# Two cross-attention layers on one core: weight means on TensorE, an earlier third batch, row tiles set apart, and a later normalisation in layer 0

### Which function is being tuned?

```python
# layer 0: 16 heads of 32, E = 512, feed-forward 4 * E
qn, kn, vn = (_layer_norm(a, ln1_g, ln1_b) for a in (x, ctx, ctx))     # eps 1e-5
Q, K, V = heads(qn @ wq + bq), heads(kn @ wk + bk), heads(vn @ wv + bv)
attn = softmax(Q @ K.T / sqrt(32))
x = x + merge(attn @ V) @ wo + bo
y = gelu(_layer_norm(x, ln2_g, ln2_b) @ w1 + b1, approximate=False) @ w2 + b2
x = x + y
# layer 1: 16 heads of 64, no norm ahead of it
qh, kh, vh = heads(x @ Wq), heads(ctx @ Wk), heads(ctx @ Wv)
w = softmax(qh / sqrt(64) @ kh.T - 2.0)
out = merge(w @ vh) @ Wfc + x
out = (out - mean) * rsqrt(var + 1e-6) * gamma + beta
```

### What does the change do?

- Opening: each weight's column mean comes from four float32 matmuls of the loaded weight with a matrix made of the gain, in place of ScalarE's scaling, GpSimd's sums and one matmul. The value bias comes from four such matmuls too. The third context batch's tiles and four extra rooms for context tiles let loads be issued ahead of the stores of the queries.
- Batch 0's queries go from SBUF straight to their place (`first_queries`); the two last value projections are put among the first maxima, behind the queries. `rstd` is turned by VectorE and stored in rows of 32.
- In the query projection ScalarE makes the high part and VectorE copies the turned context.
- Steps of layer 0: `normalise` stands half a group later in GpSimd's order, and the output's split and turn stand at slots 10, 12 and 14 in place of 7, 8 and 9.
- Behind the last projections: row tiles start at slots 0, 6, 12, 18, 21 in place of 0, 6, 12, 18, 24, with more slots between their steps; scaling and shift are one operation on VectorE in place of one on ScalarE and one on GpSimd; the second next weight is split in the last projecting step.
- In `mlp_up` the two last row tiles' steps stand 1 to 4 places later.

```diff
-        side = {0: 0, 2: 1, 5: 2, 9: 3, 13: 4, 17: 5, 21: 6}
+        side = {0: 0, 2: 1, 6: 2, 10: 3, 14: 4, 18: 5, 22: 6}
         nth = lambda T: T - EARLY + 1
-        sum_at, norm_at, low_at, turn_at = ({u + 2 * i: T for i, T in enumerate(late)} for u in (4, 5, 6, 8))
+        sum_at, norm_at, low_at, turn_at = ({u + 2 * i: T for i, T in enumerate(late)} for u in (5, 7, 9, 12))
...
-        self.var_t = 17
+        self.var_t, self.row_t = 17, 20
...
-        self.out_t = 9
+        self.out_hi_t, self.out_lo_t, self.out_t = (10, 12, 14) if layer == 0 else (7, 8, 9)
...
-        self.next = [11, 12, 13, 14] if layer == 0 else [4, 5, 10, 11]
-        self.row_acc, self.row_sum, self.row_scale, self.row_add, self.row_hi, self.row_lo, self.row_turn = 1, 4, 5, 6, 7, 8, 9
+        self.next = [5, 6, 7, 8, 14, 15, 16, 17] if layer == 0 else [4, 5, 10, 11]
+        self.row_bias = [14, 16, 18, 20, 22]
+        self.row_base = [0, 6, 12, 18, 21]
+        self.row_acc, self.row_sum, self.row_pow, self.row_final, self.row_hi, self.row_lo, self.row_turn = 1, 4, 5, 7, 8, 11, 13
         self.units = B if layer == 0 else 2 * B
...
+            first_c = [kscaled[:, i, :E] for i in range(KT - NCB)] + [f32_at(v_room, 2 * E * i, E) for i in range(KT - NCB)]
+            gain_mean = o32[:].rearrange("p (k n) -> p k n", n=P)
+            bias_spread = pv_sb[:].rearrange("p i h c -> p (i h c)")[:, :E].rearrange("p (k n) -> p k n", n=P)
...
-            qT = p_room[:, :2 * ET * ROWS].rearrange("p (a m n r) -> p a m n r", a=2, m=ET, n=2)
+            qT = k_room[:, :2 * ET * ROWS].rearrange("p (a m n r) -> p a m n r", a=2, m=ET, n=2)
...
             def store_rstd(b):
-                sp.wait_ge(rstd_made, b + 1)
-                sp.dma_start(rstd_d[b].rearrange("(t p) -> p t", p=P), rstd[:, b % 2, :], allow_slow_non_contiguous=True).then_inc(rstd_stored, 16)
+                sp.wait_ge(rstd_turned_made, b + 1)
+                for i in range(P // 32):
+                    sp.dma_start(rstd_d[b].rearrange("(t i p) -> i t p", p=32, i=P // 32)[i],
+                                 rstd_turned[32 * i:32 * i + KT, b % 2, :]).then_inc(rstd_stored, 16)
...
+            def first_queries(tiles):
+
+                sp.wait_ge(q_lo_made, 2 * tiles.stop)
+                for j in range(HPT):
+                    heads = slice(HPT * tiles.start + j, HPT * tiles.stop, HPT)
+                    for row, a in enumerate((0, 0, 1)):
+                        sp.dma_start(qstack[0][DK * row:DK * row + DK, 0, heads, :],
+                                     qT[DK * j:DK * j + DK, a, tiles, 0, :SQ]).then_inc(q_first[min(tiles.start, 1)], 16)
+
...
+                        sp.wait_ge(proj_freed, NPROJ * (u - 1) + 8)
+                        sp.dma_start(bo_row, mid_vectors[0].partition_broadcast(P)).then_inc(bo_loaded, 16)
+                        sp.wait_ge(c_lo_made, KT * B)
+                        sp.wait_ge(stats_made, KT * B)
+                        load_next_weight(1)
...
                 store_rstd(0)
                 load_rrow(0)
+                for t in range(NCB):
+                    load_ctx_tile(1, t)
                 store_ctxT(0)
-                for t in range(4):
+                sp.wait_ge(w_centred, ET)
+                sp.wait_ge(b_summed, 1)
+                for t in range(NCB, KT):
                     load_ctx_tile(1, t)
                 for i in range(2):
                     stack_k(0, 0, i)
+                first_queries(slice(0, 1))
+                for t in range(NCB):
+                    load_ctx_tile(2, t)
+                store_rstd(1)
+                load_rrow(1)
+                first_queries(slice(1, QM))
                 for m in range(QM):
                     store_queries(m)
-                    if m == 1:
-                        load_ctx_tile(1, 4)
-                        load_ctx_tile(1, 5)
-                store_rstd(1)
                 queries_stored()
-                load_q(0, 0, 0)
-                load_rrow(1)
+                place_onehot([1])
...
             def weight_mean(n):
-                pe.wait_ge(w_summed, n + 1)
-                pe.matmul(p_mean[n], ones_mean[:], w_sum, start=True, stop=True).then_inc(mean_ready, 1)
+                pe.wait_ge(gain_made, ET)
+                pe.wait_ge(w_loaded[n], 16)
+                for k in range(ET):
+                    last = pe.matmul(p_mean[n], gain_mean[:, k, :], w32[n][:, k], start=(k == 0), stop=(k == ET - 1))
+                last.then_inc(mean_ready, 1)
+
+            def value_bias():
+                pe.wait_ge(gain_spread, ET)
+                pe.wait_ge(w_centred, 2 * ET)
+                for k in range(ET):
+                    last = pe.matmul(p_max[:, 0, :], bias_spread[:, k, :], w32[1][:, k], start=(k == 0), stop=(k == ET - 1))
...
                 weight_mean(1)
+                weight_mean(2)
                 pe.wait_ge(w_lo_made, ET)
                 project(0, 0, 0, 0)
                 project(0, 0, 0, 1)
                 bias_col_sum(0, 0)
-                weight_mean(2)
                 for a in range(2, 8):
                     project(0, 0, 0, a)
-                pe.wait_ge(b_summed, 2)
-                pe.wait_ge(w_centred, 2 * ET)
-                pe.matmul(p_max[:, 0, :], ones_mean[:], b_sum, start=True, stop=True).then_inc(bias_ready, 1)
+                value_bias()
                 pe.wait_ge(w_lo_made, 2 * ET)
                 project(0, 0, 0, 8)
                 project(0, 0, 0, 9)
                 turn(KT)
                 project(0, 0, 0, 10)
                 turn(KT + 1)
+                bias_col_sum(1, 1)
                 project(0, 0, 0, 11)
-                turn(KT + 2)
-                turn(KT + 3)
-                project(0, 0, 0, 12)
-                turn(KT + 4)
-                bias_col_sum(2, 1)
-                project(0, 0, 0, 13)
-                turn(KT + 5)
-                turn(KT + 6)
+                for i in range(KT + 2, KT + RT):
+                    turn(i)
                 pe.wait_ge(turn_copied, KT + RT)
                 pe.wait_ge(w_lo_made, 3 * ET)
                 pe.wait_ge(bqs_made, 1)
@@ -1271,10 +1317,11 @@
                     ctx_transposes(1, u - 2)
...
             pe.wait_ge(q_made, 2 * QM)
             if layer == 0:
-                for a in range(NEARLY, NPROJ):
+                pe.wait_ge(vb_made, 1)
+                for hh, a in enumerate(range(NEARLY, NPROJ)):
                     project(0, 0, 0, a)
-                pe.wait_ge(vb_made, 1)
-                for hh in range(HG):
+                    max_scores(0, 0, 0, hh)
+                for hh in range(NPROJ - NEARLY, HG):
                     max_scores(0, 0, 0, hh)
                 max_transposes(0, 1, NG - 1)
...
-            def row_scale(T):
-                z, r = mid_z[T % 2], RROWS[T]
-                act.wait_ge(mid_rstd_made, T + 1)
-                act.wait_ge(mid_centred, T + 1)
-                act.activation(z[:r], z[:r], ACT.Identity, scale=mid_rstd[:r, T:T + 1]).then_inc(mid_scaled, 1)
...
-                if layer == 0 and u >= 3:
-                    ctx_copy(1, u - 3)
-                if layer == 0 and 1 <= u < KT + 1:
-                    ctx_hi(1, u - 1)
+                if layer == 0:
+                    act.wait_ge(q_made, u + 1)
+                    act.copy(q_rows(0, u // 2)[:, u % 2], p32[:, u % 3, :]).then_inc(q_hi_made, 1)
+                    if u < KT:
+                        ctx_hi(1, u)
...
+            def turn_rstd(b):
+                dve.wait_ge(rstd_made, b + 1)
+                if b >= 2:
+                    dve.wait_ge(rstd_stored, 16 * (P // 32) * (b - 1))
+                dve.transpose(rstd_turned[:, b % 2, :], rstd[:, b % 2, :]).then_inc(rstd_turned_made, 1)
...
+            def row_final(T):
+                z, r = mid_z[T % 2], RROWS[T]
+                dve.wait_ge(mid_centred, T + 1)
+                dve.wait_ge(mid_rstd_made, T + 1)
+                dve.wait_ge(b2_loaded, 16)
+                dve.scalar_tensor_tensor(z[:r], z[:r], mid_rstd[:r, T:T + 1], b2_row[:r], ALU.mult, ALU.add).then_inc(mid_normed, 1)
...
             def centre(n, k):
                 dve.wait_ge(mean_ready, n + 1)
-                dve.tensor_tensor(wg[n % 2][:, k], wg[n % 2][:, k], p_mean[n], ALU.subtract).then_inc(w_centred, 1)
+                dve.scalar_tensor_tensor(wg[n % 2][:, k], w32[n][:, k], g_scaled[:, k:k + 1], p_mean[n], ALU.mult, ALU.subtract).then_inc(w_centred, 1)
 
...
-                    if t == PV_T + HG - 1:
+                    if layer == 0 and t == PV_T:
+                        if g < 2 and outs:
+                            normalise(s - 2, NG - 2 + g)
+                        if g >= 2 and has_scores:
+                            normalise(s - 1, g - 2)
+                    if layer == 1 and t == PV_T + HG - 1:
                         if g == 0 and outs:
                             normalise(s - 2, NG - 1)
                         if g > 0 and has_scores:
```

(67 more changed lines are left out.)

247 lines of the change are left out of this document (116 added, 131 removed).

### Where does the old version spend its time?

The page is one execution under the profiler, slowest core; times in us unless marked ns, Lnnn a source line. Parts: engine busy times, 40 slices in busy tenths (PEclk is TensorE's granted clock), DMA queues, the critical chain, the costliest instruction groups (busy, mean ns, idle before and its releaser), DMA issues. The chain is left out here.

```text
span 1560.5 us, 31363 instructions
## 1 busy us (share of the span) xinstructions
PE 1389.2 (89%) x12780; PEld 874.8 (56%) x12780; DVE 870.5 (56%) x1550; ACT 698.5 (45%) x1334; POOL 499.6 (32%) x521
## 2 busy tenths in 40 slices
PE   4774998898899866899999999999999999999996
PEld 2442566565566543454455666666666666666664
DVE  5753777677676662752443445545455555455564
ACT  5342566566565644431222444444444444444431
POOL 4701575566566665201000121121121221211223
PEclk9996999999999967899999999999999999999999
DMA  6325443443433402413244232323232233323320
GB/s 191 109 63 111 90 119 100 97 113 99 96 109 108 123 21 74 172 34 105 93 151 88 66 102 61 104 66 100 44 76 76 54 105 66 100 62 93 93 70 29
DMA packets 125708, 141.73 MB, mean 91 GB/s; under 512 B 57341, under 2 KB 99837, under 8 KB 123517
## 3 DMA queue, kind: packets, MB, share of 16 engines
q1 hardware_dynamic: 125565, 139.73, 33.8%
HBM read 63.82 MB, written 22.18 MB: 55 GB/s over the span
## 5 line engine op out<-in xcount | busy, mean ns | idle before, releaser
L1537 DVE TENSOR_REDUCE attn_nmax<-attn_p_max 100x1 f32<-100x722 f32 x256 | 231.8, 906 | 200.7 <-PE attn_p_max L1028 198.2
L744 POOL TENSOR_TENSOR attn_probs<-kernel_w_first,attn_probs 128x400 f16<-128x400 f32 x96 | 90.7, 945 | 673.7 <-ACT attn_probs L1311 673.7
L1011 PE MATMUL attn_p_proj<-kv_w_v,attn_ctxT 128*128 128x512 f16 (+1 forms) x1152 | 264.3, 379 | 0.0
L1006 PE MATMUL attn_p_proj<-attn_ctxT,kv_w_k 128*128 128x361 f16 x1536 | 249.1, 317 | 4.1 <-DVE attn_knat L1570 3.5
L1301 ACT ACTIVATE kernel_w_first<-attn_p_sc,attn_score_bias 128x400 f32<-128x400 f32 x192 | 113.7, 592 | 307.7 <-PE attn_p_sc L1057 307.7
L744 POOL TENSOR_TENSOR attn_probs<-attn_p,attn_probs 128x400 f16<-128x400 f32 x192 | 196.1, 1030 | 172.1 <-ACT attn_probs L1311 169.6
L1006 PEld LDWEIGHTS attn_p_proj<-attn_ctxT,kv_w_k 128*128 128x128 f16 x1536 | 144.6, 97 | 88.6 <-DVE attn_knat L1570 9.7
L1301 ACT ACTIVATE attn_p<-attn_p_sc 128x400 f32<-128x400 f32 x192 | 96.5, 502 | 182.2 <-PE attn_p_sc L1053 172.9
L1011 PEld LDWEIGHTS attn_p_proj<-kv_w_v,attn_ctxT 128*128 128x128 f16 (+1 forms) x1152 | 110.4, 101 | 111.0
L1011 PE MATMUL attn_p_proj<-l_w_v,attn_ctxT 128*128 128x512 f16 (+1 forms) x576 | 139.9, 395 | 0.2 <-DVE attn_kscaled L1566 0.2
L1006 PE MATMUL attn_p_proj<-attn_ctxT,kernel_w_first 128*128 128x361 f16 x768 | 132.0, 324 | 2.3 <-DVE attn_kscaled L1566 2.0
(11 more groups left out here) (227 smaller groups left out, 2625.6 us busy)
## 6 DMA issues: line engine op xcount, KB each, us to landing
kv_w<-attn_knat SPq DMA_DIRECT2D x128, 180.5 KB, 3.3
attn_kstack<-attn_knat SPq DMA_DIRECT2D x192, 90.2 KB, 2.2
ctx_turned<-attn_ctxT SPq DMA_DIRECT2D x8, 1444.0 KB, 8.3
attn_ctxT<-ctx_turned SPq DMA_DIRECT2D x8, 1444.0 KB, 8.2
attn_kstack_b<-attn_knat SPq DMA_DIRECT2D x64, 180.5 KB, 3.5
attn_c<-in_ctx_dram SPq DMA_DIRECT2D x40, 256.0 KB, 2.9
kv_w_v<-in_L_xattn_w_dram SPq DMA_DIRECT2D x7, 1024.0 KB, 5.4
q_parts<-attn_probs SPq DMA_DIRECT2D x16, 200.0 KB, 2.4
```

What stands on the lines that cost most here:

```text
L744: eng.tensor_tensor(probs[:r, g % 2, 1, t, :HG * SQ], p32[:r, t % 3, :], probs[:r, g % 2, 0, t, :HG * SQ], ALU.subtract).then_inc(p_lo_mad ...
L1006: last = pe.matmul(bank[:, :HALF], w_k[:, wa, k, c0 + m * P:c0 + (m + 1) * P], ctxT[:, cpar, ca, k, n * HALF:(n + 1) * HALF], **flags)
L1011: last = pe.matmul(bank[:r, :], ctxT[:, cpar, ca, k, P * t:P * t + r], w_v[:, wa, k, c0:c0 + E], **flags)
L1537: dve.tensor_reduce(nmax[:SQ, hh:hh + 1], p_max[:SQ, :, :HALF], AX.XY, ALU.max, negate=True).then_inc(max_made, 1)
```

### What were the times without the change?

| | |
|---|---|
| time, median of three | 1561.96 us (1559.64 to 1565.10) |
| the profiled execution | 1562.31 us, span 1560.5 us |
| TensorE (PE) busy | 1389.2 us, 89% of the span |
| VectorE (DVE) busy | 870.5 us, 56% |
| ScalarE (ACT) busy | 698.5 us, 45% |
| GpSimd (POOL) busy | 499.6 us, 32% |
| mean granted TensorE clock | 0.959 of full speed |

### Faster or slower?

The kernel now needs 2.6% less time.

The changed kernel takes 1520.73 us (median of four, 1517.76 to 1521.79) beside 1561.2 us for the kernel before in the same series. The ratio is 0.974, with a 95% interval from 0.9719 to 0.9761, or 40.5 us. The forecast was 1525 us.

The account below looks back on a forecast made before the run. TensorE, busy 89% of the span, was taken to lose mostly in the opening and at layer 0's end; 29 + 6 + 3 + 2 us make 40, less 3 for stores: 37 us, so 1525 us, range 1508 to 1542.

Parts of the forecast that it names:

- Straight queries: Opening: batch 0's queries no longer go out and come back, which takes away TensorE's wait of 17.2 us.
- Moved value projections: Opening: two value projections moved into the gap behind batch 0's queries bring about 5 us of work forward.
- overlap of the maxima: Opening: maxima that ran by themselves behind the value projections overlap them and save about 3 us.
- Context copies: Opening: VectorE copying the turned context saves perhaps 4 us of the 8.4 us TensorE waited for ScalarE's copies.
- Means on TensorE: Opening: waits of 13.3 us and most of 3.6 go, twelve more float32 blocks come; net gain 2 to 4 us.
- Opening 29 us: Opening as a whole: means, straight queries, moved projections, overlapped maxima and context copies together give about 29 us.
- Later normalisation: Steady steps: it frees GpSimd ahead of the products with the values; 2 us in all.
- End of layer 0: End of layer 0: shorter row chain, wider slots and earlier weight split return about 6 us of TensorE's waits.
- Feed-forward rows: Feed-forward stage: its later row tiles return about 3 us.
- The stores' backlog: Stores of the queries still fill the one DMA queue and may hold up batch 1's keys; 3 us taken off.
- the slow outcome: Backlog and third batch's loads stall first steps over 40 us, means at lower clock: about 1570 us; slower, chance 0.03.

### Why the time fell within the forecast range, and which steps were wrong

**The main cause.** Nearly half of the gain is the way of batch 0's queries at the end of the opening and what stood on the DMA queue ahead of them. The kernel before stored the queries to device memory and loaded them back, and ahead of that load it stored a part that the forecast did not speak of, the layer norm's 768 reciprocal deviations, as elements of 4 bytes. With both put back into the changed kernel it took 1542.9 us; by the ratios that is 19.5 of the 40.5 us gained. With the queries' round trip alone put back it took 1524.2 us, 2 us more than the changed kernel, so with the round trip there the store costs the other 17. Of these, 10.2 us lie in the profiles between the first query projection and the first step, and 4.6 ahead of that projection, where the first batch's deviations are stored close behind the third weight's load. Storing the deviations in rows of 32 alone, with nothing else of the kernel before changed, gave 1552.3 us in place of 1563.6: batch 0's load landed after 4.0 us and not 12.4, and TensorE's wait for it fell from 17.2 to 8.9 us. No run puts the store alone back while the queries go straight; there no load of queries stands behind it. The other pieces that runs isolate are the later normalisation (10 us), the later row tiles of the feed-forward stage (7), the means (4) and the order of the context copies (3).

The Trainium skill, "DMA: Bandwidth & Descriptors", section "Rules for kernel authors", says that a last dimension which isn't contiguous becomes one descriptor for each element. The trace agrees in effect: the load that waits for the store was issued 9.7 us behind a store of 3 KB in the kernel before, and 2.2 us behind it with rows of 32.

**Straight queries (batch 0's, from SBUF to their place) take away 17.2 us: the wait went, but only half of it was theirs.** The forecast put the whole wait down to the way of the queries through device memory. With only the deviations' store changed, 8.3 of the 17.2 us went away; the other 8.9 are the round trip's. With the round trip put back into the changed kernel TensorE waited 7.5 us and the first attention step began 11.5 us later, yet the time rose by only 2 us (6.0 between the two profiled spans). The straight queries alone in the kernel before took the wait away and still made it 7.5 us slower (1571.9 us): VectorE then waited 19.6 us in the first step for the third batch's context tiles, queued behind the queries' stores and the single-element store. Straight queries, rows of 32 and an earlier third batch together gave 1555.6 us, a gain of 7 us where the rows alone gave 11. There the deviations' load still stood behind the 32 stores of queries, TensorE waited 3.1 us for the keys that want it, and the first step took 62.7 us and not 54.9. The changed kernel issues both the third batch and the deviations ahead of those stores.

**Moved value projections bring 5 us forward: counted twice.** If the wait goes away, projections put into its place save nothing more; they had only been moved. From the last turned tile to the first step, the stretch fell from 24.9 to 11.9 us with 5.5 us of projections in it, so 18.5 us in all, where 17.2 + 5 + 3 had been added up to 25. The 18.5 are the wait and 1.3 us of overlap of the maxima with these projections, for which the forecast had 3.

**Context copies give 4 us: too little.** From the first query projection to the last turned tile the stretch fell from 30.3 to 20.9 us. With only the order changed in the kernel before (ScalarE copies the turned tile ahead of the query tile's evacuation) the waits of 1.7 us went away and the last query tile ended 4.9 us earlier, so the order and not the engine made them. There the time fell by only 3 us, and the load of the queries took 2.7 us of it back. The rest of the 9.4 us is not separated by a run.

**Means on TensorE net 2 to 4 us: right for the means alone.** Alone in the kernel before they gave 4 us (1559.1 us), without the value bias. Four blocks cost 3.67 us at the higher clock, about 0.9 us each, near the forecast's half of 2.08. The changed kernel's queries are projected 6.7 us earlier, of which 5.5 are the two value projections moved behind them. So about 1 us is left there for the means and the value bias, whose four matmuls took 3.6 us.

**Opening 29 us: right as a sum by luck.** The two profiles show 29.2. The forecast's own terms add up to 31 to 33 us and not to the 29 that it carried on, and too much for the queries and the moved projections and too little for the copies cancelled.

**Later normalisation 2 us in the steps: too little.** With it put back the kernel was 10 us slower (1531.3 us): TensorE waited 9.1 us again ahead of the products with the values, which want the probabilities' low parts that GpSimd makes behind a division, and the six steps took 346.6 us, not 338.6. TensorE is idle 9.6 us less in the changed kernel's steps, and 1.6 us of that go into the same matmuls, granted 0.95 and not 0.96 of the clock. Against the kernel before the six steps are only 5.9 us shorter: 9.2 us less idle, and 3.3 us more for the same 3,216 matmuls at 0.95 and not 0.97.

**End of layer 0 gives 6 us: wrong.** It gained 8.8 us behind the last projecting step and lost 9.2 us in that step (58.8 in place of 49.6 us), which now holds the second weight's split and the first residual sums. With the later normalisation put back the two stretches took 55.5 and 75.9 us, 2.3 us more than the 129.1 of the kernel before. So the other edits at this end cost 2.3 us in sum, and the normalisation gave 1.9 back. In the last projecting step TensorE waited 4.6 us for maxima where it had waited 0.6, and was busy 3.0 us longer for the same work, granted 0.94 and not 1.00. GpSimd waited 3.3 us there for rows of `x`, with the low parts of the probabilities queued behind it. No run undoes the early split, so that it is the cause is argued and not shown.

**Feed-forward rows give 3 us: too little.** The stage gained 8.1 us. With the row tiles' old places it took 83.5 us in place of 77.3, and the kernel 7 us more (1529.2 us); TensorE waited 5.1 us for the low part of a row tile. In the kernel before this wait was 6.2 us, and in the changed one 0.7. The clock is the rest: over the stage it was granted at 0.91 in the kernel before and at 0.97 in the changed one, and the 24 matmuls right behind the wait took 7.08 us and 4.24 us. The Trainium skill, "TensorE: Matmul & The Clock Gate", section "What's actually happening", has idleness put the array at half its clock until it has been busy again; these two durations agree.

**The stores' backlog costs 3 us: less is seen.** The first step is 1.1 us longer than before. No part of the slow outcome came about, as the third batch and the deviations are issued ahead of the stores; with these behind them the same straight queries did slow the kernel.

**The sum.** The terms missed in both directions. By the two profiles the end of layer 0 gave 6.4 us less than forecast; the steps with the backlog gave 6.9 more, the feed-forward stage 5.1 more, and the rest of the kernel, for which nothing was forecast, 1.7. That the time lies 4 us from the forecast is partly luck.

### What carries over to other kernels?

A wait that names a load tells where TensorE stood, not what made the load late: read what else was issued on that queue just before it, above all small scattered stores, and what stands behind it. Removing one wait pays only when the next thing in the queue is ready too; here the straight queries alone made the kernel slower. When work is moved into a gap that another edit closes, count it once.

### What did the runs show that was not expected?

- A store of 3 KB in 4-byte elements kept the queue's next dependent load back by 9.7 to 11.6 us, and the 300 KB load issued right behind it took 12.4 to 14.3 us in place of 3.9 to 4.0.
- Time gained or lost ahead of the steps need not reach the end whole. With the queries' round trip put back the first step began 11.5 us later, and the same six steps were 4.3 us shorter, at a granted clock of 0.96 and not 0.95. It is no rule: in the kernel before, with the first step 9.4 us earlier through the rows of 32 alone, the six steps kept their length (344.9 and 344.5 us).
